# A recurrent layer with product-key experts: expert pipeline one tile earlier, state readout on TensorE with the states stationary

### What is the reference?

```python
def step(S, inp):
    r_, w_, k_, v_, kk_, b_ = inp
    sab = jnp.einsum('bhvk,bhk->bhv', S, kk_)
    S = S * jnp.exp(w_)[:, :, None, :] + sab[..., None] * b_[:, :, None, :] + v_[..., None] * k_[:, :, None, :]
    y = jnp.einsum('bhvk,bhk->bhv', S, r_)
    return (S, y)
_, y = jax.lax.scan(step, S0, (rh, wh, kh, vh, kkh, bh))
...   # y is normalised by head, a bonus is added, times a gate g, times the output matrix
# experts
s1, s2 = q1 @ K1.T, q2 @ K2.T                      # 64 keys each, 8 heads
v1, i1 = top_k(s1, 10); v2, i2 = top_k(s2, 10)
vals, best = top_k(v1[..., :, None] + v2[..., None, :], 10)
h = gelu(einsum('bsd,bshkd->bshk', x, W_down[idx])) * softmax(vals)
out = einsum('bshk,bshkd->bsd', h, W_up[idx])
# together
x = x + attention(xn) * silu(experts(xn))
```

### What was edited?

- Each expert tile is handled two rounds earlier. Tile 0 is picked in the turn ahead of the scan (three slots of the 32-slot schedule in each slot from the fourth on, on DVE, ACT and PE); in the scan rounds 2t and 2t+1 do the picking of tile t+1 and the expert products of tile t. The shorter schedule of the last tile is gone, and no expert product is left behind the scan.
- The readout's products on GpSimd (`zr`) are gone. TensorE takes a state of the ring (128x128, and 128x64 for the first segments) as stationary operand, and as moving operand `r` or `k` laid out by head in `rbd`, which ScalarE writes with sixteen activations a round. Four matmuls a step; steps 1 and 3 of each four issue those of two steps each. A matmul writes the columns of up to three places, of which later ones are written again.
- ScalarE copies the result each four steps (two copies), and 12 small DMAs store it.
- The outputs then come by state row instead of by head, so the end puts the starting states into another form (`start_h`) and makes the outputs with 64 matmuls of 256 columns that select rows and add the share of the start, in place of 32 of 64 columns and a DVE sum.
- Some expert products move by a step (`down`, `UP_ROWS`); the one-hot product of `weights` loses its double width.

```diff
-              "down": (3, 3, 4, 4, 8, 8, 9, 9, 10, 10, 11, 11, 12, 12, 13, 13)}
-LAST_EXPERTS_AT = {"one_hots": (-1, 1, 2, 3, 4, 5, 6, 7), "weights": (0, 1, 3, 4, 5, 6, 7, 8),
-                   "weigh": (3, 4, 5, 6, 7, 8, 9, 10),
-                   "down": (0, 0, 0, 0, 0, 0, 1, 1, 1, 1, 1, 1, 2, 2, 2, 2)}
+              "down": (3, 3, 5, 5, 7, 7, 9, 9, 10, 10, 11, 11, 12, 12, 13, 13)}
-UP_ROWS = (0, 5, 10, 17, 18, 20, 25, 32)
+UP_ROWS = (0, 4, 10, 14, 17, 20, 25, 32)
+AHEAD_FROM, AHEAD = 4, 3
+READOUTS_AT = {1: (-2, -1), 3: (-2, -1)}
...
-                self.r, self.t = r, r // 2
+                self.r, self.t = r, r // 2 + 1
...
+            def slots(self, j):
+                if self.r >= 0:
+                    return [self.jt + j]
+                at = AHEAD * (j - AHEAD_FROM)
+                return list(range(max(at, 0), min(at + AHEAD, JT))) or [-JT]
...
+            def keep_y(b):
+                sp.wait_ge(s_ys, b + 1)
...
+                for s in range(OWN):
+                    for row, kind, p0 in ((2 * s, 0, s), (2 * s + 1, 0, OWN + s), (2 * OWN + s, 1, s)):
+                        sp.dma_start(bass.AP(kept_y.tensor, row * N * SEG * H + steps.start * H, [[SEG * H, N], [1, n]]),
+                                     v(ys, ((b % 2 * 2 + kind) * OWN + s) * NY + at, (1, n), p0=p0 * N, n=N)).then_inc(s_k_y[b % 2], 16)
...
-            def readout_products(r, q, part):
-                m, kind = divmod(part, KINDS)
-                base = m * ZH + q * SS
-                if kind == 0:
-                    ...
-                i = gp.tensor_tensor(v(zr, base + (kind - 1) * ZK, (STEPS, OWN), (OT, N), (1, STEPS)),
-                                     states(STEPS * q, m * HW + (kind - 1) * OWN * N, OWN, STEPS),
-                                     v(r_t[r % 2], m * OT + q * SS, (STEPS, OWN), (0, N), (1, STEPS)), ALU.mult)
...
+            def outputs(b):
+                act.wait_ge(s_y, b + 1)
+                need(act, s_k_y[b % 2], 16 * KINDS * OWN * (b // 2))
+                at = b % 2 * 2 * OWN * NY
+                sc.copy(v(ys, at, (1, OWN * NY)), v(ps_f, 0, (1, OWN * NY)))
+                sc.copy(v(ys, at + OWN * NY, (1, OWN * NY), n=FIRST * N),
+                        v(ps_f, OWN * NY, (1, OWN * NY), n=FIRST * N)).then_inc(s_ys, 1)
+            def by_head(p, kind, rows, done):
+                for h in range(HH):
+                    i = sc.activation(v(rbd, (2 * p + kind) * BD + h, (HH, HALVES * OT)), rows, ACT.Identity,
+                                      scale=c_("headones", h * N, (1, 1)))
+                i.then_inc(done, 1)
...
-                        if j % STEPS == STEPS - 1:
-                            for m in range(HALVES):
-                                need(dve, s_z[m], (step + 1) // STEPS - 1)
+                        if j % STEPS == STEPS // 2:
+                            need(dve, s_y, step // STEPS)
...
-            def readout(r, pair, rows):
-                ...
-                    i = mm(v(ps_f, m * KINDS * OT + pair * 2 * SS, (OT, KINDS), (1, 2 * SS)),
-                           c_("spread", N - 1 - row, (1, P)),
-                           v(zr, m * ZH + row * OT + pair * 2 * SS, (ZK, KINDS), (1, 2 * SS)), row == 0, row == N - 1)
+            def readout(g):
+                ...
+                for kind, step, n, most in ((0, g, P, 3), (1, g - 1, FIRST * N, 2)):
+                    for m in range(HALVES):
+                        more = min(most, STEPS - at)
+                        i = mm(v(ps_f, kind * OWN * NY + (at * HALVES + m) * HH, (NY, OWN), (H, more), (1, HH), n=n),
+                               v(ring, step % RING * SW + m * HW + kind * 2 * OWN * N, (1, n)),
+                               v(rbd, (r % 2 * 2 + kind) * BD + (m * OT + q * SS + i_) * HH,
+                                 (STEPS * HH, OWN), (0, more), (1, HH)))
...
-            def share_of_start(c):
-                ...
-                        i = mm(v(part_banks[c][0], m * ET + o * STEPS, *tokens),
-                               v(start_bd, (o * HALVES + m) * P, (1, P)),
-                               v(k_rows, m * OWNED + c * ET + o * STEPS, *tokens))
+            def outputs_of(c):
+                ...
+                for m in range(HALVES):
+                    for o in range(2):
+                        for pair in range(HH // 2):
+                            i = mm(v(part_banks[c][0], m * ET, (1, ET), p0=2 * N * pair, n=2 * N),
+                                   v(start_h, ((m * 4 + pair) * 2 + o) * 2 * N, (1, 2 * N), p0=2 * N * c, n=2 * N),
+                                   v(k_y, m * HH + 2 * pair + o, (H, SEG), p0=2 * N * c, n=2 * N), o == 0, o == 1)
...
-            up_products(tiles - 1, 0, LAST_UP_ROWS[0])
...
-                up_products(tiles - 1, LAST_UP_ROWS[s - 1], LAST_UP_ROWS[s])
```

More of the change, by code:

```diff
@@ L397, in build @@
         s_state = sem("s_state")
-        s_z = [sem(f"s_z{m}") for m in range(HALVES)]
+        s_rbd = sem("s_rbd")
+        s_kbd = sem("s_kbd")
         s_y = sem("s_y")
-        s_yr = sem("s_yr")
-        s_k_y = sem("s_k_y")
+        s_ys = sem("s_ys")
+        s_k_y = [sem(f"s_k_y{i}") for i in range(2)]
         s_k_gate = sem("s_k_gate")
@@ L628, in _ @@
                     broadcast_v(QUARTERS * r + QUARTERS - 1)
-                if turn.silu and turn.jt == 0:
+                if turn.silu and turn.jt == 0 and r < rounds:
                     keep_silu(t - 2)
+                if r < 0:
+                    sp.wait_ge(s_fxtp, 1)
+                    sp.dma_start(x_ff[:, :], own_x(1, 2 * QUARTERS)).then_inc(s_fx, 16)
+                if turn.readout:
+                    keep_y(QUARTERS * r - 1)
                 if r + 2 < rounds:
@@ L633, in _ @@
                     sp.dma_start(x_in[:, :], round_of_x(n + 1)).then_inc(s_x, 16)
[L634 to L637, removed]
-                    for m in range(HALVES):
-                        sp.dma_start(bass.AP(kept.tensor, (4 * P * HALVES + m) * OWNED + (r - 1) * J,
-                                             [[HALVES * OWNED, P], [OWNED // FIRST, FIRST], [1, J]]),
-                                     v(yr, (m * KINDS + 2) * OT, (J, FIRST), (1, J))).then_inc(s_k_y, 16)
+                if turn.scan:
+                    keep_y(QUARTERS * r)
                 if turn.project:
@@ L652, in _ @@
                     sp.wait_ge(s_c3, n + 1)
-                    keep(3, n, v(gate, 0, (OT, HALVES), (1, OT)), s_k_gate)
+                    keep(1, n, v(gate, 0, (OT, HALVES), (1, OT)), s_k_gate)
                     broadcast_v(QUARTERS * n + 1)
+                if turn.scan:
+                    keep_y(QUARTERS * r + 1)
                 if turn.jt and t + 2 in range(tiles):
@@ L657, in _ @@
                     sp.dma_start(x_ff[:, :], own_x(t + 2, 2 * QUARTERS)).then_inc(s_fx, 16)
+                if turn.scan:
+                    keep_y(QUARTERS * r + 2)
                 if turn.project:
@@ L668, in _ @@
                 part_x(c)
+            for c in EP:
                 part_silu(c)
@@ L766, in _ @@
                                 times_k(QUARTERS * r + q, m)
[L767 to L771, removed]
                     if turn.project:
@@ L777, in _ @@
                         norm_root(n + 1)
-                    if turn.jt + j == TILE_NORM_AT and turn.tile_in:
+                    if TILE_NORM_AT in turn.slots(j) and turn.tile_in:
                         tile_norm_root(t + 1)
@@ L793, in silu, with tile_bank, rows_in, queries_in @@
                 sc.activation(sg_f[:, :], v(ps_h, 0, (1, C)), ACT.Tanh, scale=0.5 / WSCALE).then_inc(s_thf, 1)
+            def outputs(b):
[10 more added lines that the diff above has]
+                i.then_inc(done, 1)
+            def tile_bank(u):
+                return ps_a0 if u else ps_f
+            def rows_in(u):
+                act.wait_ge(s_fxtp, u + 1)
+                need(act, s_xh, u)
+                sc.copy(xq[:, :], v(tile_bank(u), 0, (1, HALVES * P))).then_inc(s_fxt, 1)
+            def queries_in(u):
+                act.wait_ge(s_q, u + 1)
+                need(act, s_sel, u)
+                for m in range(4):
+                    i = sc.activation(v(q_t, m * P, (1, P)), v(tile_bank(u), m * P, (1, P)), ACT.Identity,
+                                      bias=c_("bq", m, (1, 1)))
+                i.then_inc(s_qt, 1)
+            def scores_in(u, half):
+                act.wait_ge(s_scp, 2 * u + half + 1)
+                need(act, s_sel, u)
+                sc.copy(v(scores, 512 * half, (1, 512)), tile_bank(u)[:, :]).then_inc(s_scores, 1)
             for turn in turns():
@@ L797, in _ @@
                 for j in range(J):
-                    jt = turn.jt + j
-                    if turn.silu and jt == 0:
+                    if turn.scan and j and j % STEPS == 0:
+                        outputs(QUARTERS * r + j // STEPS - 1)
+                    if turn.readout and j == 0:
+                        outputs(QUARTERS * r - 1)
```

(160 more changed lines are left out.)

260 lines of the change are left out of this document (114 added, 146 removed).

### What did one profiled run look like?

How to read it: one execution, slowest core, us unless ns; L and a number is a source line. 1 busy time by engine, 2 the same in 40 slices (tenths; PEclk the granted TensorE clock), 3 DMA queues, 4 the chain that set the end, 5 groups by cost and what they waited for, 6 DMA issues and landing times.

```text
span 1335.7 us, 23485 instructions; the slowest of 8 cores (1321.2 to 1335.7 us)
## 1 busy us (share of the span) xinstructions
PE 1112.5 (83%) x8198; PEld 918.1 (69%) x8198; DVE 1136.6 (85%) x3578; ACT 348.4 (26%) x867; POOL 914.2 (68%) x1164
## 2 busy tenths in 40 slices
PE   2665868889887999789988989899979988887977
PEld 2543747667776878677867878677867776666865
DVE  3188798999999999999998898999998999895425
ACT  0412131514151313313150315231331415001013
POOL 0257896878787787879776877788786877775000
PEclk9995978999998899989997899989996999789987
DMA  9201010101010110101010101001010101000160
GB/s 300 92 18 32 19 41 19 39 19 42 22 36 22 22 44 3 47 8 49 16 38 19 42 24 30 27 14 52 1 48 10 38 15 39 11 7 5 46 227 32
DMA packets 81430, 53.96 MB, mean 40 GB/s; under 512 B 53408, under 2 KB 78112, under 8 KB 80288
## 3 DMA queue, kind: packets, MB, share of 16 engines
q1 hardware_dynamic: 81312, 52.47, 13.6%
HBM read 41.97 MB, written 10.49 MB: 39 GB/s over the span
## 4 chain that ended last, share of the span: by engine, by line
DVE 43%; PE 34%; issue 10%; POOL 7%; ACT 5%; DMA 1%; SPq 1%; DVEq 0%; POOLq 0%; ACTq 0%
PE ps_a L1557 9%; PE ps_f L1557 8%; PE ps_u L1557 7%; PE ps_h L1557 7%; DVE ring L1533 5%; DVE t_kk L1516 5%; DVE ps_u L1522 5%; POOL zr L711 2%; POOL t_dvk L736 2%; DVE scores L1182 2%; PE ps_s L1557 2%; DVE topi L1139 1%; DVE gh L1277 1%; DVE scores L1187 1%; DVE oh L1263 1%
## 5 line engine op out<-in xcount | busy, mean ns | idle before, releaser
L736 POOL TENSOR_TENSOR t_dvk<-ring,decay 128x384 f32<-128x384 f32 x256 | 229.0, 895 | 200.2 <-DVE ring L1533 200.2
L1557 PE MATMUL ps_u<-t_kk,cst 128*128 128x384 f32 x512 | 258.4, 590 | 128.6 <-DVE t_kk L1516 127.0
L1557 PEld LDWEIGHTS ps_f<-zr,cst 128*128 128x128 f32 x2048 | 269.1, 210 | 20.0 <-issue 6.4
L1557 PE MATMUL ps_f<-zr,cst 128*128 128x96 f32 x2048 | 272.0, 293 | 0.0
L711 POOL TENSOR_TENSOR zr<-ring,r_t 128x256 f32<-128x256 f32 x256 | 216.2, 859 | 0.0
L1557 PEld LDWEIGHTS ps_u<-t_kk,cst 128*128 128x128 f32 x512 | 87.3, 211 | 167.2 <-DVE t_kk L1516 163.1
L1522 DVE TENSOR_TENSOR ps_u<-ps_u,behind 128x384 f32<-128x384 f32 x256 | 141.9, 554 | 52.9 <-PE ps_u L1557 52.3
L742 POOL TENSOR_TENSOR t_dvk<-t_dvk,vk 128x128 f32<-128x128 f32 x256 | 162.8, 636 | 24.2
L1557 PE MATMUL ps_h<-xh,wdown 128*128 128x128 f32 x1024 | 135.1, 288 | 25.4 <-ACT gh L922 25.1
L1557 PEld LDWEIGHTS ps_h<-xh,wdown 128*128 128x128 f32 x1024 | 127.9, 201 | 40.1 <-ACT gh L922 35.4
L1516 DVE TENSOR_TENSOR t_kk<-ring,ps_k 128x384 f32<-128x384 f32 x256 | 139.6, 545 | 3.7
(11 more groups left out here) (265 smaller groups left out, 1684.9 us busy)
## 6 DMA issues: line engine op xcount, KB each, us to landing
vk<-v_scratch SPq DMA_DIRECT2D x128, 128.0 KB
x_in<-in_x SPq DMA_DIRECT2D x16, 256.0 KB, 2.7
wdown<-in_down SPq DMA_DIRECT2D x1, 4096.0 KB, 25.1
wup<-in_up SPq DMA_DIRECT2D x1, 4096.0 KB, 36.3
zr<-kept SPq DMA_DIRECT2D x3, 1024.0 KB, 9.2
cst<-in_params SPq DMA_DIRECT2D x1, 2651.5 KB, 11.9
kept_v<-xxx SPq DMA_DIRECT2D x16, 128.0 KB, 1.9
kept<-yr SPq DMA_DIRECT2D x32, 64.0 KB, 2.0
```

The lines of the kernel that those rows point to most:

```text
L736: gp.tensor_tensor(v(t_dvk, 0, *STATE), state_after(j - 1), of_step(decay[turn.par], j), ALU.mult).then_inc(s_pd, 1)
L1557: return te.matmul(o, lhs, rhs, start=first, stop=last)
```

### How fast was the old version?

| | before |
|---|---|
| median of 3 runs | 1337.71 us (1334.99 to 1369.87) |
| profiled execution: time, span of slowest core | 1337.44 us, 1335.7 us |
| busy over the span: PE, DVE, POOL, ACT | 1112.5, 1136.6, 914.2, 348.4 us |
| 32 steps in the middle (600 to 743 us): PE, DVE, POOL, ACT busy | 126.78, 133.34, 112.24, 39.86 us of 143 |
| first 32 steps, 68 to 212 us: PE, DVE busy | 101.86, 122.23 us of 144 |
| DVE in 450 to 1050 us, 132 steps: idle ahead of `ps_u` (the second product), ahead of `ring` | 19.8 us, 1.1 us |
| first and last step's `t_kk` | 68.4 us, 1209.2 us |
| granted TensorE clock, eight cores | 0.883 to 0.916 |

### What was predicted before the run?

DVE and TensorE were taken to bind the scan together. From 1338 us: middle tiles -36, first tile +12, last tile -20, later start +20, end -17, giving 1297 us, range 1250 to 1332.

### Faster or slower?

New time over old: 1.025, so slower.

The changed kernel takes 1371.8 us (median of 6 runs, 1367.81 to 1375.83) against 1335.9 us measured beside it: a ratio of 1.025 (95% interval 1.023 to 1.028), slower. The forecast was 1297 us.

A forecast was written before the change was run, and what follows sets the result against it.

The forecast's parts named there:

- The smoother readout takes a little of the wait for TensorE: In the scan: with DVE's smaller slowdown, it brings 32 steps to about 137 us instead of 143.
- Six such tiles: Middle tiles of the scan: 32 steps at about 137 us instead of 143 give 36 us over six tiles.
- The way to the other side: Scan: TensorE's odd steps overrun 4.5 us and ScalarE's activations hold up the gelu, leaving 1370 us; slower had 0.10.
- VectorE relieved of GpSimd: In the scan: without GpSimd's readout products, DVE's slowdown shrinks by about 5 us in 32 steps.
- TensorE's readout does not get lighter: In the scan: TensorE keeps 2048 readout passes at 133 ns each, and soon binds.
- The head: Ahead of the scan: picking the first tile is about 39 us of DVE work, partly in idle time; 20 us later start.
- First and last tile: In the scan: the first gets expert products beside its picking, +12 us; the last loses its picking, -20 us.
- The end: Behind the scan: 42 us of expert products and readouts go, stores and output sums come; a gain of 17 us.
- the new output sums: Behind the scan: 128 passes of 256 columns at 216 ns, 28 us against 4 x 1.8 us, so 20 us more.
- The last stores: Behind the scan: about 5 us more of exposed work.

### Why was the prediction wrong?

**Main cause.** The kernel got slower because two of the steps that hold two readouts and two pairs of expert products, steps 3 and 9 of 32, ran mostly with TensorE at 1.2 GHz. The readout of two states at a time, in every second step, leaves the steps between without any; TensorE idled 2.5 us ahead of the passes of step 3 (1.3 us before), its clock dropped, and the 32 passes of step 3 took 6.6 us. The sum of the next step, on which the chain of states hangs, stands behind them. Step 4 took 8.94 us against 5.97 us before, at a mean clock over steps 3 and 4 of 0.60 against 0.86. With 36 otherwise useless passes added in a tile's steps 1, 2 and 14 and the pairs left in place, the clock stayed at 2.4 GHz in steps 3 and 4, step 4 took 4.88 us, and the kernel took 1336.7 us instead of 1371.8 us. With the same work read out one state a step it took 1308.8 us; there the pile was shorter as well.

The changed kernel by itself shows the same at step 10, behind step 9. Every tile has the same passes there, but not the same clock: in 23 of 48 tiles (tiles 1 to 6 on eight cores) the mean clock of steps 9 and 10 was 0.57 or 0.58 and step 10 took 8.0 to 8.2 us, in 22 it was 0.68 and the step took 6.7 to 6.8 us, and in 3 it was 1.00 and the step took 4.2 us.

That the pairing alone makes the idle time is not shown. With one state read out a step TensorE still idled 1.9 us ahead of step 3, and the clock of step 3 was 0.68, against 0.53 in the changed kernel and 0.72 before.

**"The smoother readout takes a little of the wait for TensorE": this step failed.** It was only smoother to look at. VectorE's wait for the state sum grew from 52.3 to 143.7 us, and a middle tile (32 steps) went from 144.4 to 150.7 us where 137 us were forecast for 143. Six such tiles were to save 36 us and cost 38 us instead: of the 75 us between forecast and result, this term is 74. I had compared the work in a full step (2.1 us of readout, 2.1 us of expert products, 0.9 us for the state sum) with the mean step of 4.5 us, at prices from full and half clock mixed (133 ns a pass). Neither the mean step nor the mean price holds: step 3 lasts 3.8 us, and its 32 passes took 3.8 us at 2.4 GHz and 6.6 us at 1.2 GHz. The kernel before had 32 passes in one such step 3 too, but its readout also gave step 2 some work (12 passes), and in the trace of before the step behind it took 4.82 us where the clock was full (10 of 48 tiles) and 6.3 us in the mean where it was not.

**The clock was left out of the sum.** Over the scan the mean granted clock went from 0.90 to 0.82 on the slowest cores. The fall follows lean steps: with 12 passes added in step 2, which left 1.1 us idle ahead of step 3, the clock of step 3 was 0.5 to 0.6 in 39 of 48 tiles all the same; with 16 there and 4 in step 1, which left 0.45 us, it was 1.00 in all 48. The Trainium skill, in TensorE: Matmul & The Clock Gate, "A second HAM failure mode: psum-queue depth-cycling", tells of a kernel whose short idle times between groups of matmuls swing the clock between both states and cost throughput. By that rule the trace agrees: 2.65 us of idle time, then 7 us at 0.50.

**The way to the other side was named, with the right time and half the reason.** It gave 1370 us for odd steps that overrun, together with ScalarE's new activations holding up the gelu. The odd steps did overrun. ScalarE did not hold up TensorE: TensorE's idle time ahead of the first expert products, which wait for the gelu, fell from 25.4 to 0.2 us. That the time came out near 1370 us is in part luck: it was reckoned as 0.5 us on a third of the steps, from mean prices and without the clock, while step 4 of 32 alone grew by 3.0 us and step 10 by 2.5 us. This way had been given a tenth.

**VectorE relieved of GpSimd: right, and larger than put.** 5 us in 32 steps were forecast, 40 us in all; VectorE's busy time fell by 65 us with all but the same instructions (for instance 2048-element compares from 1604 to 1373 ns). The scan got none of it: VectorE's wait for the state sum grew by 91 us. The Trainium skill, SBUF — State Buffer, "SBUF: two separate sides", says that a GpSimd operation that reads SBUF and a VectorE operation with two operands in SBUF exclude each other for whole instructions. The trace agrees: the longest of the 512-element compares (`oh_e`), which have two such operands, fell from 1071 to 740 ns when GpSimd's busy time fell from 914 to 584 us.

**TensorE's readout does not get lighter: right.** 2048 passes before and after; 272.0 us busy before, 302.6 us after at the lower clock.

**The head:** picking the first tile ahead of the scan was to cost 20 us; the first step began 11.8 us later.

**First and last tile:** +12 and -20 us were forecast. By the starts of `t_kk`, in the mean of the eight cores, the first 32 steps took 147.7 us against 133.9, and the last 31 took 131.0 us against 132.6. With one state read out a step the last 31 took 120.0 us: more than half of the gain was there and was lost to the paired readout.

**The end:** a gain of 17 us was forecast, 31 us came. The term mis-sized is the new output sums, taken as 128 passes of 256 columns at 216 ns, 28 us. They took 9.3 us. The last stores were put at 5 us and took 12.9 us of the chain, which eats part of that. From the chain of waits behind the scan: the stores begin and what follows them, then the sums begin and what follows them:

```profile
1274.48 0.30 SPq L590
...
1287.36 0.52 SPq L594
...
1321.08 2.36 PE ps_a L1589 x20
...
1330.42 2.00 PE ps_a L1589 x2
```

The matmuls of the sums are 32 rows by 32 columns of the array, four beside one another on different columns:

```profile
L1589 PE MATMUL ps_s<-wdown,start_h 32*32 32x256 f32 x32 | 3.8, 617 | 0.0
```

Each lasts 617 ns and yet 32 keep TensorE busy for 3.8 us, so they overlap. The Trainium skill, TensorEngine Tiling (Array Packing), "The Solution", has the array work as independent tiles of 32x32; its "Theoretical Speedup" gives up to 4x where one dimension is at most 32. The trace agrees in kind: 73 ns a pass at a mean granted clock of 0.68, against 216 ns at 1.00 for the last 128x256 passes of the full array before, 3.0 times.

**What the change is worth without its flaw.** With one state read out in each step the first step began at 82.6 us, the scan took 1123.0 us (1140.8 before) and what lies behind the last step's start 101.1 us (126.5 before). That is the span of 1306.7 us of its slowest core (1335.7 before), and 1308.8 us for the kernel. On these two cores the six middle tiles give 11 us, the last tile 16 us and the end 25 us; the later start takes 14 us and the first tile 9 us. VectorE's busy time is 64 us less than before, but its wait for the state sum is 42 us more (94.2 against 52.3 us), so most of the relief of VectorE is taken back by waits for TensorE.

**What stays open.** Two amounts of added work were tried and none between. How much of the 63 us that the even readout gave back is the shorter pile and how much the clock (0.81 against 0.60 in steps 3 and 4) was not separated. No run raised the clock of steps 10 and 26 on purpose; for step 10 there are only the differences between tiles given above. The 35 us of the added passes are not all step 4: it gives 4.1 of the 5.5 us a tile.

### What carries over to other kernels?

Where one engine works in order for a chain of short steps, price the work of each step against that step's own length, and price it at the clock that the engine will have there. Bunching work in every second step cost twice here: the full step's sum came late, and TensorE's clock was at 1.2 GHz when the 32 passes of step 3 came, as it had idled 2.5 us just ahead of them. Before believing a forecast that evens out TensorE's load, look for the steps that it empties.

### What did the runs show of the hardware that was not expected?

- Adding useless matmuls made a kernel faster: 36 passes more in a tile's steps 1, 2 and 14 took it from 1371.8 to 1336.7 us, for the most part by holding the clock of steps 3 and 4 at 2.4 GHz (step 4 gave 4.1 of the 5.5 us that a tile got shorter).
- The same 32 passes took 6.6 us at 1.2 GHz and 3.8 us at 2.4 GHz.
- Four matmuls on different 32-column groups overlap: 128 passes of 256 columns in 9.3 us, at a mean granted clock of 0.68.
